# A vision block with soft experts on one core: Phi normalised before its transpose, one group's sums ahead of the first expert, and a new order of stages and loads

**Trace summary.** One profiled execution on the slowest core, in us unless ns is written; L12 is line 12 of the kernel. 1 busy time (PEld: TensorE's weight loads), 2 busy tenths in 40 slices (PEclk: granted clock), 3 DMA queues, 4 the chain that ended last, 5 costly groups with the idle time before them and its releaser, 6 DMA issues.

```text
span 345.4 us, 7547 instructions
## 1 busy us (share of the span) xinstructions
PE 313.8 (91%) x2620; PEld 287.4 (83%) x2620; DVE 256.8 (74%) x421; ACT 220.8 (64%) x461; POOL 45.2 (13%) x83
## 2 busy tenths in 40 slices
PE   6499688379999999999999999999999999999993
PEld 6398555269999998999899989998999899989992
DVE  0236869976888878878887888788878887887752
ACT  1035514447887688767876878687868767876740
POOL 1013311050021022003100310031003102100000
PEclk9879959969999999999999999999999999999997
DMA  4994000000454555454445535553654454545012
GB/s 161 231 398 185 1 3 0 0 0 2 138 183 128 194 163 173 149 171 160 160 163 174 165 147 179 196 189 107 229 195 161 123 196 160 171 148 165 23 44 68
DMA packets 23052, 48.40 MB, mean 140 GB/s; under 512 B 2397, under 2 KB 14333, under 8 KB 23038
## 3 DMA queue, kind: packets, MB, share of 16 engines
q1 hardware_dynamic: 23038, 48.21, 43.4%
HBM read 41.51 MB, written 0.39 MB: 121 GB/s over the span
## 4 chain that ended last, share of the span: by engine, by line
PE 76%; DVE 11%; issue 5%; DMA 3%; ACT 2%; SPq 1%; POOL 1%; DVEq 0%
PE R L863 22%; PE EO L876 20%; PE R L856 12%; PE EO L877 9%; PE Y L890 3%; PE R L821 3%; DMA watC<-wattnC_dram 3%; DVE xCl L512 2%; PE R L721 2%; DVE xABl L512 1%; ACT xABh L363 1%; PE R L922 1%; DMA eog<-eot 1%; DVE w1l L478 1%; DVE xnp L556 1%
## 5 line engine op out<-in xcount | busy, mean ns | idle before, releaser
L876 PE MATMUL EO<-w2s,hh 128*128 128x384 f32 x384 | 114.3, 362 | 0.0
L877 PE MATMUL EO<-w2s,hl 128*128 128x192 f32 x384 | 96.1, 250 | 0.0
L351 ACT ACTIVATE hf<-R,raw 128x256 f32<-128x256 f32 x192 | 73.5, 479 | 31.5 <-PE R L863 31.5
L876 PEld LDWEIGHTS EO<-w2s,hh 128*128 128x128 f32 x384 | 72.2, 188 | 2.8 <-issue 1.9
L877 PEld LDWEIGHTS EO<-w2s,hl 128*128 128x128 f32 x384 | 73.4, 191 | 0.0
L496 DVE TENSOR_TENSOR hl<-hf,hh 128x512 fp32r<-128x512 f32 x96 | 63.5, 690 | 4.1
L863 PE MATMUL R<-xABh,w1h 128*128 128x256 f32 x192 | 57.6, 300 | 0.0
L863 PE MATMUL R<-xABl,w1h 128*128 128x256 f32 x192 | 54.2, 282 | 0.0
L863 PE MATMUL R<-xABh,w1l 128*128 128x256 f32 x192 | 54.2, 282 | 0.0
L478 DVE TENSOR_TENSOR w1l<-raw,w1h 128x1152 fp32r<-128x1152 f32 x32 | 43.4, 1355 | 12.2 <-ACT w1h L333 12.2
L483 DVE TENSOR_TENSOR w2s<-raw,w2s 128x1152 fp32r<-128x1152 f32 x32 | 44.6, 1395 | 0.6 <-ACT w2s L338 0.6
(11 more groups left out here) (168 smaller groups left out, 434.1 us busy)
## 6 DMA issues: line engine op xcount, KB each, us to landing
raw<-wts_dram SPq DMA_DIRECT2D x32, 579.0 KB, 4.9
raw<-wts_dram SPq DMA_DIRECT2D x32, 576.0 KB, 4.0
eog<-eot SPq DMA_DIRECT2D x64, 96.0 KB, 2.9
pe_exp<-xT_dram SPq DMA_DIRECT2D x4, 384.0 KB, 10.5
eog<-wtokT_dram SPq DMA_DIRECT2D x1, 576.0 KB, 3.8
phA<-phi_dram SPq DMA_DIRECT2D x1, 512.0 KB, 9.1
wat<-wattnA_dram SPq DMA_DIRECT2D x1, 385.5 KB
out_dram<-xn SPq DMA_DIRECT2D x2, 192.0 KB, 2.0
```

The lines of the kernel that those rows point to most:

```text
L351: g = nc.scalar.activation(hf[:, at:at + ROWS], R[:, k, m * ROWS:(m + 1) * ROWS], ACT.Gelu, bias=raw[:, slot, W1 + W2 + t:W1 + W2 + t + 1])
L876: mm(EO[:, r, 0:2 * D], hh[:, par, t, rows], w2s[:, par, t, :], start=(t == 0), stop=False)
L877: x = mm(EO[:, r, 0:D], hl[:, par, t, rows], w2s[:, par, t, 0:D], start=False, stop=(t == HT - 1))
```

**Timings so far.**

| | us |
|---|---|
| time, median of 3 (lowest to highest) | 349.43 (348.77 to 352.69) |
| the profiled execution's own time | 347.72 |
| its span | 345.4 |
| TensorE (PE) busy | 313.8 (91% of the span) |
| VectorE (DVE) busy | 256.8 (74%) |
| ScalarE (ACT) busy | 220.8 (64%) |
| GpSimd (POOL) busy | 45.2 (13%) |
| first product of the first expert starts at | 76.18 |
| last product of the logits starts at | 63.45 |

**Task.**

```python
h = tok(x)                                  # (8, 64, 192): patches @ W.T + b
h = h + attention(layernorm(h))             # softmax over the 64 tokens of an image
u = layernorm(h)
# experts: E = 32 experts, S = 32 slots each, hidden H = 768
xn = l2norm(u, axis=2)
phin = scale * l2norm(phi, axis=0)          # phi: (192, 32, 32)
logits = einsum('bld,des->bles', xn, phin)
d_w = softmax(logits, axis=-1)              # over the 32 slots of one expert
c_w = softmax(logits over all E*S)          # over 1024 columns
slots = einsum('bld,bles->besd', xn, d_w)
hid = gelu(einsum('besd,edh->besh', slots, w1) + b1)
eo = einsum('besh,ehd->besd', hid, w2) + b2
out = h + einsum('bkd,blk->bld', eo, c_w)
```

**Modification.**

- Phi is loaded with its columns on partitions (`phT`). ScalarE squares it with the sum of each row accumulated, GpSimd takes the power, VectorE multiplies by the scale, ScalarE scales Phi, and TensorE transposes the result. Before, squares were summed and the factors spread by products on TensorE, and VectorE scaled Phi.
- The attention weights are loaded first; the tokens' tiles are laid out so that each partition reads one contiguous piece, and all come ahead of Phi.
- For the last tile the maximum, the exponential and the sum are taken of the first 128 of 1,024 columns first. The other maxima follow before the low parts of the first slots. Of all tiles only the sums of the first four experts stand ahead of the first expert; those of the next four follow, and the other sums and the gates are done beside experts 0 to 2.
- The first expert's slots are split off ahead of those of the other three (`FIRST_SLOTS`). The gates' transposes and the bias product move behind, to the fourth expert.
- At the third expert of each group ScalarE splits the next second weights behind the slots' high parts.
- The order of the stages on each engine is new, and some values use other PSUM banks.

Cut to its core:

```diff
+ALL, OWN, REST = slice(0, EG * S), slice(0, S), slice(S, EG * S)
+FIRST_SLOTS = (((1, ALL), (0, OWN), (2, OWN), (3, OWN)), ((0, REST), (2, REST), (3, REST)))
+MORE = len(FIRST_SLOTS[1])
...
             def tokens_in(t):
-                c = slice(P * t, P * t + P)
-                sp.dma_start(xTs[:, :, c], xT[:, :, c]).then_inc(tok_in[t], 16)
+                sp.dma_start(xTs[:, t, :, :], xT[t]).then_inc(tok_in[t], 16)
+            sp.dma_start(wat[:, :], wattnA).then_inc(attn_in, 16)
+            sp.dma_start(watC[:, :], wattnC).then_inc(attn_in, 16)
             sp.dma_start(wtk, wtokT).then_inc(wtok_in, 16)
             tokens_in(0)
             sp.dma_start(rb[:, :], tokbias.partition_broadcast(P)).then_inc(bias_in, 16)
-            sp.dma_start(scl[:, :], scale.partition_broadcast(P)).then_inc(bias_in, 16)
-            sp.dma_start(wat[:, :], wattnA).then_inc(attn_in, 16)
-            sp.dma_start(watC[:, :], wattnC).then_inc(attn_in, 16)
-            sp.dma_start(phA[:, :], phi[0:P, :]).then_inc(phi_in, 16)
-            sp.dma_start(phC[:, :], phi[P:D, :]).then_inc(phi_in, 16)
             for t in range(1, NT):
                 tokens_in(t)
+            sp.dma_start(scl[:, :], scale.partition_broadcast(P)).then_inc(scl_in, 16)
+            sp.dma_start(phT[:, :, :], phi).then_inc(phi_in, 16)
...
-            def phi_squares(_):
-                act.wait_ge(phi_in, 32)
-                nc.scalar.activation(phsqC, phC[:, :], ACT.Square)
-                nc.scalar.activation(phsq, phA[:, :], ACT.Square).then_inc(phsq_up, 1)
+            def phi_squares(half):
+                act.wait_ge(phi_in, 16)
+                for c in range(4 * half, 4 * half + 4):
+                    x = nc.scalar.activation(junk[:, c, :], phT[:, c, :], ACT.Square, accum_out=pss[:, c:c + 1])
+                x.then_inc(phsq_up, 1)
+            def phi_scale(half):
+                act.wait_ge(phs_up, 1)
+                for c in range(4 * half, 4 * half + 4):
+                    x = nc.scalar.activation(phT[:, c, :], phT[:, c, :], ACT.Copy, scale=phs[:, c:c + 1])
+                x.then_inc(phin_up, 1)
...
-                nc.scalar.activation(pe_exp[:, t, :], pe_exp[:, t, :], ACT.Exp).then_inc(lge_up, 1)
+                near = slice(0, GC if t == NT - 1 else E * S)
+                nc.scalar.activation(pe_exp[:, t, near], pe_exp[:, t, near], ACT.Exp).then_inc(lge_up, 1)
+            def logits_rest(_):
+                act.wait_ge(rest_up, 1)
+                nc.scalar.activation(pe_exp[:, NT - 1, GC:], pe_exp[:, NT - 1, GC:], ACT.Exp).then_inc(lge_up, 1)
...
-            act.wait_ge(gT_mm, NT)
-            nc.scalar.activation(gateT[:, :], EO[0:E, 0, :], ACT.Copy).then_inc(gT_up, 1)
...
+            turns((fold_vo, (7.7,)), (phi_squares, (12.3, 14.9,)), (phi_scale, (19.6, 22.5,)),
+                  (phi_hi, (25.6, 30.1,)), (x1T, (14.4, 19.0, 24.1, 27.7,)), (keys, (17.0, 21.0, 26.9, 32.0,)),
...
+                  (logits_rest, (54.7,)), (expert_max, (39.6, 50.3, 50.7, 55.7,)),
+                  (slots_hi_first, (53.4, 56.0,)), (gelu_table, (57.4,)),
...
@@ -443,7 +476,7 @@
                         w2_split(e + 1, (i + 1) % 2, (i + 1) % EG, j + (i + 1) // EG)
                     if more:
                         gelu(e + 1, (i + 1) % 2, (i + 1) % EG, j + (i + 1) // EG)
-                    if more and not end:
+                    if more and i != 2:
                         w2_split(e + 1, (i + 1) % 2, (i + 1) % EG, j + (i + 1) // EG)
...
-                            if i == 1:
+                            if first and i == EG - 1:
+                                act.wait_ge(gT_mm, 1)
+                                nc.scalar.activation(gateT[:, :], Y[0:E, 0, :], ACT.Copy).then_inc(gT_up, 1)
+                            if i == (EG - 1 if first else 1):
                                 act.wait_ge(cwT_mm, j + 1)
                                 wait(act, comb, j)
                                 nc.scalar.activation(cwT[:, :], R[:, G, :], ACT.Copy).then_inc(cwT_up, 1)
                             if i == 2 and not last:
                                 slots_hi(j + 1)
+                                w2_split(e + 1, (i + 1) % 2, (i + 1) % EG, j + (i + 1) // EG)
...
+            def slots_lo_first(part):
+                for n, (q, cols) in enumerate(FIRST_SLOTS[part]):
+                    hi, lo = ((xABh, xABl), (xCh, xCl))[q // 2]
+                    dve.wait_ge(sl_hi, 4 * part + n + 1)
+                    nc.vector.tensor_tensor(images(lo, q % 2)[:, cols, :], slot_bank(q, True)[:, cols, :],
+                                            images(hi, q % 2)[:, cols, :].bitcast(F32), ALU.subtract).then_inc(sl_lo, 1)
...
+                if t < NT - 1:
+                    dve.wait_ge(lg_mm, 2 * t + 2)
+                    lg = logit_banks(t).rearrange("p a (e s) -> p (a e) s", s=S)
+                    subtract_max(t, lg, 0, E).then_inc(lgm_up, 1)
+                else:
+                    dve.wait_ge(lg_mm, 2 * t + 1)
+                    subtract_max(t, by_expert(logit_banks(t)[:, 0, :], 0, EG), 0, EG).then_inc(lgm_up, 1)
+            def less_max_rest(_):
+                t = NT - 1
+                subtract_max(t, by_expert(logit_banks(t)[:, 0, :], EG, E // 2), EG, E // 2)
+                dve.wait_ge(lg_mm, 2 * t + 2)
+                subtract_max(t, by_expert(logit_banks(t)[:, 1, :], 0, E // 2), E // 2, E).then_inc(rest_up, 1)
...
+                link(nc.vector.tensor_reduce(sE[:, t, a:b], by_expert(pe_exp[:, t, :], a, b), AX.X, ALU.add))
+                return nc.vector.reciprocal(rE[:, t, a:b], sE[:, t, a:b])
             def sums(t):
                 dve.wait_ge(lge_up, t + 1)
-                link(nc.vector.tensor_reduce(sE[:, t, :], pe_exp[:, t, :].rearrange("p (e s) -> p e s", s=S), AX.X,
-                                             ALU.add))
-                nc.vector.reciprocal(rE[:, t, :], sE[:, t, :]).then_inc(rE_up, 1)
+                sum_of(t, 0, EG).then_inc(rE_up, 1)
+            def sums_next(_):
+                dve.wait_ge(lge_up, NT + 1)
+                link(nc.vector.tensor_reduce(sE[:, :, EG:2 * EG],
+                                             pe_exp[:, :, GC:2 * GC].rearrange("p t (e s) -> p t e s", s=S), AX.X, ALU.add))
+                nc.vector.reciprocal(rE[:, :, EG:2 * EG], sE[:, :, EG:2 * EG]).then_inc(rE1_up, 1)
+            def sums_rest(t):
+                link(sum_of(t, 2 * EG, E))
...
-            def phi_diagonals(_):
+                dve.wait_ge(phsq_up, 2)
+                nc.vector.tensor_scalar(pss[:, :], pss[:, :], L2_EPS2, None, ALU.max).then_inc(phss_up, 1)
+            def phi_factor(_):
                 dve.wait_ge(pinv_up, 1)
-                dve.wait_ge(bias_in, 32)
-                dve.wait_ge(id_up, 2)
-                link(nc.vector.tensor_scalar(pss[:, :], pinv[:, :], scl[:, 0:1], None, ALU.mult))
-                nc.vector.tensor_tensor(dsc, ident[:, :].unsqueeze(1).broadcast_to([P, E * S // P, P]),
-                                        pss[:, :].unsqueeze(2).broadcast_to([P, E * S // P, P]),
-                                        ALU.mult).then_inc(dsc_up, 1)
...
+                dve.wait_ge(scl_in, 16)
+                nc.vector.tensor_scalar(phs[:, :], pinv[:, :], scl[:, 0:1], None, ALU.mult).then_inc(phs_up, 1)
...
+            turns((fold_qk, (6.2,)), (phi_sums, (17.2,)), (phi_factor, (19.3,)), (phi_lo, (27.0, 31.5,)),
...
+                  (less_max_rest, (52.3,)), (token_max, (38.5, 49.6, 49.9, 54.6,)),
+                  (sums, (42.9, 48.7, 50.0, 50.6,)), (slots_lo_first, (54.8,)),
+                  (lambda _: w1_split(0, 0, 0, 0), (19.5,)), (lambda _: w1_split(1, 1, 1, 0), (41.2,)),
+                  (lambda _: w2_split(0, 0, 0, 0), (51.0,)))
+            sums_next(0)
+            slots_lo_first(1)
...
                         h_split(e + 1, (i + 1) % 2)
+                    if first and i < 3:
+                        sums_rest(i)
+                    if first and i == 2:
+                        sums_rest(3)
+                        gates(0)
...
-            def folds(_):
+            def fold_qk(_):
                 pe.wait_ge(attn_in, 32)
                 fold(Y[:, :, 0:D1], KC, QC, D1).then_inc(gqk_mm, 1)
+            def fold_vo(_):
                 fold(EO[:, :, 0:D], VC, OC, D).then_inc(gvo_mm, 1)
...
+            def phi_T(part):
+                if part == 0:
+                    pe.wait_ge(id_up, 2)
+                    pe.wait_ge(gqk_up, 1)
+                for a in range(2):
+                    if part == 0:
+                        pe.wait_ge(phin_up, a + 1)
+                    else:
+                        pe.wait_ge(phl_up, a + 1)
+                    for c in range(4 * a, 4 * a + 4):
+                        n = slice(P * (c % 4), P * (c % 4) + P)
+                        if part == 0:
+                            x = nc.tensor.transpose(Y[:, a, n], phT[:, c, 0:P], ident[:, :])
+                        else:
```

(91 more changed lines are left out.)

188 lines of the change are left out of this document (83 added, 105 removed).

**Forecast.** TensorE was taken to bound the kernel from 76.2 us on, and ahead of that the latency of the chain into the first expert's product. Front and tail gains less waits, 5 + 7 - 2 = 10 us, gave 349.4 to 339 us, range 333 to 346.

**Outcome.** The kernel now needs 3.4% less time.

| | before | after |
|---|---|---|
| time, median (lowest to highest), us | 349.3 (348.77 to 352.69) | 336.68 (336.35 to 336.92) |
| ratio to before, 95% interval | | 0.9664 (0.9623 to 0.9705) |
| span of the profiled execution, us | 345.4 | 334.4 |
| last product of the logits ends at | 63.68 | 49.33 |
| first expert's product starts at | 76.18 | 56.24 |

What follows compares the result with a forecast made beforehand.

Steps and rivals of the forecast that it cites:

- a danger: Strongest other side: a stage queued in the new order holds a ready one, as Phi's squares the tokens' copies; with VectorE's load, 351 us.
- The tail: Between last logits and first expert's product, 63.8 to 76.2 us: 12.4 us cut to some 7, a gain of 5.
- The front: Ahead of the last logits: earlier loads and some 3 us less VectorE work, counted as 7 us gain in all.
- The token products: Token matmuls, ending at 27.7 us, should end 5 to 8 us sooner with attention weights first and contiguous tokens ahead of Phi.
- What is given back: Beside the first four experts: deferred VectorE work costs 2 us of TensorE waits.
- VectorE's added load: About 10 us of maxima, sums and gates land beside the first four experts.
- The slack: In the first four experts' stretch VectorE was taken as already busy 21.37 of 25.10 us.

**Why the prediction was right, and what it missed.**

The measured outcome, 336.68 us against 349.3 (ratio 0.9664), was forecast as 339 us, within 333 to 346. The direction and the place were right: the whole gain lies ahead of the first expert's product. One of the three terms of the sum held, and the errors of the other two largely cancelled.

**The main cause is the new order of stages together with stages that fit it.** With new loads, new Phi and deferred sums kept and the stages put back in one form of the order of before, the kernel took 347.1 us: 2.2 us of the gain. The new order adds 10.4. It does so without changing VectorE's work ahead of the first product (37.04 us with the old order, 36.87 with the new); it takes its idle time from 28.12 to 19.37 us. The order is no gain alone: on the old stages with new loads it took 351.2 us, where the new loads alone took 345.4. The prediction gave the order no term. It named it only as a danger, and that danger came true: ScalarE waited for Phi until 14.7 us, and the first tile's copies, whose transposes had ended by 13.5 us, ran at 16.1.

**The tail, forecast as 12.4 us cut to some 7, a gain of 5.** This held. From the end of the last logits to the first expert it took 12.5 us and takes 6.9, a gain of 5.6. What was said to remain does remain ahead of the first low parts: the passes over the last tile's other 896 columns take 2.5 us and the weight split 1.4. The runs bear out the cause as well: with all sums and gates put back ahead of the first expert the tail took 15.2 us and that expert's product started 6.8 us later, and with the old order of stages but the sums deferred it stayed at 7.0 us.

**The front, forecast as 7 us of gain.** This is the first term that was mis-sized: the last logits end 14.4 us earlier (63.7 to 49.3 us). With the old order of stages and all else changed they end at 58.2 us, so 5.5 us come from the loads, Phi and the sums that left it, and 8.8 from the order. The token products were to end 5 to 8 us sooner by the loads. They end 7.3 us sooner, but with the loads changed alone only 2.5, as TensorE's products on the attention weights then still stand behind the first token product; put back alone in the changed kernel the old loads cost 3.9 us there. On the start of the first expert the loads were worth 3.2 and 3.0 us in these two runs. So that step came out right by the help of the order. The new Phi alone moved the first expert by 2.6 us for 5.0 us less work on VectorE.

**What is given back, forecast as 2 us.** This is the second: it is 7.9 us. TensorE idles 4.5 us longer in the first four experts, 3.9 in one wait for the low parts of the second group's slots, which VectorE reaches behind deferred sums and gates. With each of the deferred sums cut to a thirty-second of its columns that wait fell to 2.4 us and the time to 334.0. About 3.0 us are products at a lower granted clock, which the prediction left out, and 0.4 moved work. VectorE's added load was seen, though put at about 10 us where 7.2 came into the first four experts. The slack was read from a stretch that begins 8.7 us after the first expert's product (21.37 of 25.10 us busy, 85%); over the four experts VectorE was busy 22.03 of 29.23 us, 75%. So less work met more slack than was thought, and the cost was still four times the forecast: I took a share of slack where it was a queue position ahead of a needed result.

So 5 + 7 - 2 = 10 stands for 5.59 + 14.35 - 7.94 = 12.00 up to the sixth expert. The front's gain was 7.4 us larger than forecast and the loss 5.9, and that the time came out within 3 us of the forecast is luck to that extent.

**What stays open.** The share of the 10.4 us that single positions hold. Moving Phi's factor alone as in the new order gave 348.6 us, moving the first tile's stages alone 350.0, both no better than 347.1. TensorE's clock is a part: with the old order its mean was 0.89 ahead of the first product in place of 0.97, and the same 272 products took 3.1 us more; up to the sixth expert another 2.2 us. Whether the low clock makes the waits or the waits the low clock was not separated. Nor was another form of the old order tried, or the net worth of the deferral settled, which lies between 0 and 3 us.

**What to carry to other kernels.**

When several engines run fixed in-order queues, price the queue, not the pass: what a stage costs is what stands behind it and needs the engine. A tail right ahead of a needed result can be priced by its passes (some 7 us forecast, 6.9 measured), as VectorE was busy for nearly all of it; a phase with much idle time cannot. A stage order fitted to one set of durations should be fitted again after stages change; here it was worth 10.4 us on the new stages and cost 5.8 on the old ones. The same holds for loads: weights that land early help only if the product that uses them is early in its engine's order. Work deferred into a busy stretch should stand behind the next result that the bounding engine needs there, or its gain in start comes back.

**What the runs showed of the hardware.**

Two kernels with the same products ahead of the first expert, with the new and the old order of stages, differed in granted clock, 0.97 and 0.89 in the mean, 46.39 and 49.49 us of TensorE time. In the changed kernel the clock stood at its lower level of 1.2 GHz as the first expert's product began: its first 18 products of the chain took 2.29 us, against 1.33 before. An earlier start can thus begin slower. The load of the first tokens also differed between executions: in two kernels with the same order of loads TensorE waited for it until 8.21 and 10.07 us, and all that followed moved with it. And a VectorE norm of 0.38 us took 2.32 beside one GpSimd subtraction of 2.35 us, a cost that VectorE's busy time shows as work. It was seen the other way round too: in the changed kernel a GpSimd power of one column, 0.55 to 0.62 us elsewhere in this phase, took 1.60 us when it started at 40.34 us, 0.17 us into a VectorE weight split of 1.35 us.
